# Cross-attention with a mixture of experts on one core: the order of the shift's store, of GpSimd's experts and layer norm, and the engine of the row statistics

## The chip, the core and the metric

The kernel runs on one core of a Trainium2 chip. A core has TensorE (PE in the profile; its weight loads are PEld), VectorE (DVE), ScalarE (ACT), GpSimd (POOL) and SyncE (SP), which here issues most of the DMAs. Each engine takes its instructions in the order of the program, and semaphores hold an instruction until others are done. The metric is the device time of one execution in microseconds; less is better.

## What is computed

`x` is 8 x 512 x 256. It goes through one cross-attention with 16 heads of 16 columns and then through a layer in which each row is handled by one expert of eight. Cut to what matters:

```python
q = decoded @ Wq.T + bq; k = encoded @ Wk.T + bk; v = encoded @ Wv.T + bv   # decoded = layernorm(x)
attn = softmax(einsum('bhqd,bhkd->bhqk', q, k))
y = einsum('bhqk,bhkd->bhqd', attn, v).reshape(B, Sq, D) + decoded
x = x + (y - mean(y)) * rsqrt(var(y) + 1e-5) * gamma + beta
t = layernorm(x); chosen = argmax(t @ gate_w.T)
x = x + t + expert_w[chosen] @ t
```

## The kernel before

All is float32, parts of it split into a high and a low half (float32r) so that products keep their precision. The work has three stages. In the first, up to about 107 us of the profiled execution, queries, keys and values of the eight batches are projected; queries and keys go to DRAM (`op_scr`), values stay in SBUF. The last stage, from about 513 us, loads the rows sorted by expert, normalizes them, multiplies them by their expert and stores them.

Between the two lies the **attention loop** of `GALL` = 32 periods, one for each batch and group of four heads. In period G each engine has its own list, written out by hand:

- TensorE makes plain scores of period G + 2 (`score`, L1322, 16 matmuls in eight units, one for each unit of two row tiles), the shifted and transposed scores of period G (`shifted`, L1432, 16 matmuls), the products with the values of period G - 1 (`attend`, L1446), and the gate's entry for row tile G - 4 (L1458, L1462).
- VectorE takes the row maxima of G + 2 (`row_maxima`, L945, eight), transposes the 32 columns of maxima (`transpose_max`, L951), brings the attention's result of G - 2 back to rows (`token_major`, L1029, L1032), and chooses the experts of a batch (`choose`, `settle`, in two periods of every four).
- ScalarE takes the exponentials (L824, 16), the high part of the next shift (`high_shift`, L755), copies the result out of PSUM (`take_zT`, L810) and the gate's entry (`take_entry`, L845), and makes the statistics for the layer norm of tile G - 3: `row_mean` (L830) and `row_square` (L836).
- GpSimd copies values (`copy_v`, L636), makes the shift's low part (`low_shift`, L580), adds beta to the residual (L642), does the layer norm of tile G - 3 (`y_scale`, L648 to L653, and `make_x1`, L659 to L664), adds the attention of tile G - 2 to its rows (`add_z`, L625, L630), and scatters the finished rows to DRAM (`scatter`, L670, four row tiles of a batch in two periods of every four). In periods 18, 19, 20, 21, 24 and 25 it also prepares the experts: `add_identity` (L677) and `cut_expert` (L684, L686). The statistics of the last four tiles come from VectorE (`ON_ACT`).
- SyncE loads queries and keys of period G + 3 (`load_op`, L459, eight DMAs), stores the shift of G + 1 (`store_shift`, L467), fetches it back as two extra rows of the query operand (`fetch_shift`, L475, four DMAs), and loads the residual rows (L515). The experts, 2 MB, are loaded by one DMA in period 17 (L522).

The **shift** is the negative row maximum that the softmax takes off. Its way is: row maxima of G + 1 (VectorE, in period G - 1), transposition, high part (ScalarE), low part (GpSimd), store and fetch (SyncE). The first shifted matmul of G + 1 waits for the fetch. A plain score's bank holds two units, so TensorE's unit n waits for the row maxima of unit n - 2, and a shifted score has three banks, freed by exponentials.

In the last stage ScalarE takes standard deviations for pairs of rows (`take_std`, L876), normalizes the pairs (`normalize`, L883) and makes high parts of their transposes (`high_xfT`, L891); VectorE makes the low parts (L1259), TensorE transposes (L1515) and multiplies (`mix`, L1301).

## Time and profile before

| | |
|---|---|
| median of 3 runs | 611.79 us (603.16 to 627.68) |
| profiled execution | 600.03 us, span 598.3 us |
| mean granted TensorE clock, profiled | 0.925 |
| busy: TensorE, VectorE, ScalarE, GpSimd | 509.2, 482.5, 420.5, 288.8 us |

The profile is one execution of its own. Busy times are those of instructions, and a matmul's end is modelled, so a busy TensorE isn't one at its peak. In a timeline a row is: start, duration, engine, line, operation, output<-input, count, and in brackets the idle time before it and what ended it. In the chain each row is a step of the work that ended last, with its start and its length.

### The profile page before, as it was taken

To read this page: it belongs to the slowest core of one execution; us is meant where nothing else is said; L and a number is where in the kernel's file an instruction comes from. 1 tells how busy PE (TensorE), PEld (TensorE's weight loads), DVE (VectorE), ACT (ScalarE), POOL (GpSimd) and SP (SyncE) were. 2 spreads that over 40 slices of the span, in tenths; PEclk is the share of its full clock that TensorE was granted. 3 is DMA by queue.
4 is the path that set the end of the run, shared out by engine and by line. 5 is a ranking of instruction groups with operands and counts; after the bars stand their busy time and mean duration, and the time that the engine had idled before them with its cause. 6 is when DMAs were issued, how large, how long until landed. Compare 5 with 4: busy or idle time off the path is not lost.

```text
span 598.3 us, 10794 instructions
## 1 busy us (share of the span) xinstructions
PE 509.2 (85%) x3052; PEld 275.0 (46%) x3052; DVE 482.5 (81%) x865; ACT 420.5 (70%) x881; POOL 288.8 (48%) x475
## 2 busy tenths in 40 slices
PE   4999998999999999999997979898999982087770
PEld 3888874433334444444433434343443332076660
DVE  6998877879989999999997778898898336468870
ACT  5556652578888989898887777888898971066650
POOL 9212313002454455555545494747763486117673
PEclk9999996589999999999999889999999996569996
DMA  8699983533363233334336333332340101326540
GB/s 266 223 323 349 316 271 118 141 99 82 94 157 82 73 88 111 92 81 121 95 84 191 98 95 85 98 86 70 105 121 15 32 19 62 95 83 175 154 129 31
DMA packets 62600, 74.94 MB, mean 125 GB/s; under 512 B 21966, under 2 KB 37710, under 8 KB 62288
## 3 DMA queue, kind: packets, MB, share of 16 engines
q1 hardware_dynamic: 59088, 65.86, 37.6%
q0 software_dynamic: 3456, 8.41, 4.0%
q8 instruction: 25, 0.41, 0.3%
q14 instruction: 31, 0.25, 0.1%
HBM read 46.95 MB, written 28.33 MB: 126 GB/s over the span
## 4 chain that ended last, share of the span: by engine, by line
PE 49%; DMA 13%; POOL 12%; DVE 8%; issue 7%; SPq 6%; ACT 3%; ACTq 0%; POOLq 0%; DVEq 0%
PE ps L1446 11%; PE ps L1322 11%; PE ps L1301 10%; PE ps L1432 9%; DMA sh_scr<-shift_parts 5%; DMA q_op<-sh_scr 5%; SPq L475 4%; POOL sorted_scr L670 3%; DVE row_max L945 2%; PE ps L1353 2%; DMA k_free<-sorted_scr 2%; PE ps L1515 1%; PE ps L1462 1%; PE ps L1358 1%; POOL rows L661 1%
## 5 line engine op out<-in xcount | busy, mean ns | idle before, releaser
L945 DVE TENSOR_REDUCE row_max<-ps 128x2 f32<-128x1024 f32 x256 | 305.4, 1211 | 42.3 <-PE ps L1322 40.7
L824 ACT ACTIVATE work<-ps 128x512 f32<-128x512 f32 x512 | 279.4, 600 | 51.9 <-PE ps L1432 47.6
L1432 PE MATMUL ps<-q_op,k_op 50*128 50x512 f32 x512 | 207.2, 468 | 19.9 <-DMA q_op<-sh_scr 16.5
L1322 PE MATMUL ps<-k_op,q_op 48*128 48x512 f32 x512 | 173.4, 462 | 4.0 <-DVE row_max L945 3.8
L1446 PE MATMUL ps<-work,v_aug 128*32 128x512 f32 x1024 | 138.1, 615 | 0.7 <-POOL v_aug L636 0.3
L1322 PEld LDWEIGHTS ps<-k_op,q_op 48*128 48x128 f32 x512 | 79.0, 197 | 118.8 <-DVE row_max L945 82.7
L1432 PEld LDWEIGHTS ps<-q_op,k_op 50*128 50x128 f32 x512 | 93.3, 192 | 73.5 <-ACT work L824 34.6
L720 POOL DMA_INDIRECT out<-q_free,work x40 | 39.4, 985 | 40.1 <-DVE q_free L1270 29.2
L648 POOL TENSOR_SCALAR rs<-mv 128x1 f32<-128x1 f32 x28 | 5.3, 191 | 108.1 <-ACT work L836 108.1
L576 POOL TENSOR_TENSOR experts_hi<-work,experts_hi 128x1024 fp32r<-128x1024 f32 x7 | 17.1, 2443 | 44.3 <-ACT experts_hi L761 44.3
L670 POOL DMA_INDIRECT sorted_scr<-rows,work x32 | 32.9, 1029 | 11.5 <-issue 7.5
L1029 DVE STREAM_TRANSPOSE zt<-zT 128x256 f32<-128x256 f32 x64 | 38.2, 602 | 0.0
L1446 PEld LDWEIGHTS ps<-work,v_aug 128*32 128x32 f32 x1024 | 21.0, 108 | 37.4 <-issue 34.1
L1301 PE MATMUL ps<-experts_hi,xfT_hi 128*128 x80 | 25.5, 319 | 13.0 <-ACT xfT_hi L891 8.3
L580 POOL TENSOR_TENSOR shift_parts<-maxT,shift_parts 128x32 fp32r<-128x32 f32 x32 | 8.2, 255 | 57.5 <-ACT shift_parts L755 57.5
L1515 PE MATMUL ps<-identity,work 128*128 128x128 f32 x80 | 13.3, 296 | 20.3 <-ACT work L883 20.3
L742 ACT ACTIVATE parts<-ps,bias_q 128x512 fp32r<-128x512 f32 x16 | 10.2, 685 | 25.5 <-PE ps L1301 25.5
L876 ACT ACTIVATE work<-work,eps 128x2 f32<-128x2 f32 x20 | 5.9, 295 | 30.4 <-DVE work L1231 29.0
L845 ACT ACTIVATE work<-ps 128x264 f32<-128x264 f32 (+4 forms) x34 | 13.1, 385 | 18.1 <-PE ps L1462 12.8
L1301 PE MATMUL ps<-xfT_lo,experts_hi 128*128 128x256 f32 x128 | 24.4, 292 | 0.0
L1301 PEld LDWEIGHTS ps<-experts_hi,xfT_hi 128*128 128x128 f32 x80 | 16.2, 202 | 17.6 <-issue 17.6
L642 POOL TENSOR_TENSOR weights<-weights,beta_bc 128x256 f32<-128x256 f32 x32 | 23.5, 735 | 0.0
(162 smaller groups left out, 823.8 us busy)
## 6 DMA issues: line engine op xcount, KB each, us to landing
op_scr<-parts SPq DMA_DIRECT2D x32, 512.0 KB, 4.0
q_op<-op_scr SPq DMA_DIRECT2D x64, 128.0 KB, 2.6
k_op<-op_scr SPq DMA_DIRECT2D x64, 128.0 KB, 2.8
k_free<-sorted_scr SPq DMA_DIRECT2D x40, 128.5 KB, 2.5
work<-in_ctxT SPq DMA_DIRECT2D x8, 512.0 KB, 5.5
work<-in_x SPq DMA_DIRECT2D x8, 512.0 KB, 5.9
q_op<-op_scr SPq DMA_DIRECT2D x64, 64.0 KB, 2.5
k_op<-op_scr SPq DMA_DIRECT2D x64, 64.0 KB, 2.8
```

The source lines that it names most:

```text
L475: sp.dma_start(q_op[row:row + 1, PAIRS * g:PAIRS * (g + 1), :].bitcast(F32).rearrange("x h (t a r) -> x (h t) a r", a=4, r=32), sh_scr[g % ...
L642: nc.gpsimd.tensor_tensor(x_res[T % XR], x_res[T % XR], beta_bc[:, :], ALU.add).then_inc(x_beta, 1)
L670: nc.gpsimd.indirect_dma_start(sorted_scr, bass.IndirectOffsetOnAxis(ap=dest[:, b % 2, t:t + 1], axis=0), rows[:, TT * b + t, :], None).th ...
L720: nc.gpsimd.indirect_dma_start(out_rows, bass.IndirectOffsetOnAxis(ap=out_at[:, i % RR:i % RR + 1], axis=0), results[i % RR], None, bounds ...
L824: nc.scalar.activation(probs[slot], st_bank("st", G, h, kt), ACT.Exp).then_inc(exp_done, 1)
L945: nc.vector.reduce_max(row_max[:, i, at:at + 2], mx_bank(G, unit), AX_X).then_inc(max_done, 1)
L1029: nc.vector.transpose(zt[:, i, half, :], zT[:, i, :].rearrange("p (a c) -> p c a", c=DH)[:, half]).then_inc(zt_done, 1)
L1301: ins = nc.tensor.matmul(dst, l, r, start=(n == 0), stop=(n == len(pairs) - 1))
L1322: ins = nc.tensor.matmul(mx_bank(G, unit)[:, second, :], q_op[rows_of, pair, qt * P:(qt + 1) * P], k_op[rows_of, pair, :], start=True, sto ...
L1432: nc.tensor.matmul(bank, k_op[rows_of, pair, kt * P:(kt + 1) * P], q_op[rows_of, pair, :], start=True, stop=True).then_inc(st_ready, 1)
L1446: ins = nc.tensor.matmul(ps[2 * DH * h:2 * DH * (h + 1), ZT_BANK, :], v_aug[:, G % 2, kt, h, :], probs[slot_of[G, h, kt]], start=(kt == 0) ...
L1515: ins = nc.tensor.transpose(ps[:, XFT_BANKS[i], at:at + P], xf[i][:, j, c * P:(c + 1) * P], identity[:, :])
```

## The change

Five things change. SyncE's loads for period G + 3 are split: the four query loads stay ahead of the shift's store, the four key loads move between store and fetch. GpSimd's order in a period becomes: values, low part of the shift, beta, an expert, the scatters, the layer norm, `add_z`; the experts are loaded and prepared one at a time in periods 17 to 24 and 18 to 25. The statistics of all tiles come from VectorE (`y_bn` behind the second row maxima, `y_aggr` behind the third), and ScalarE's two passes go. VectorE's transposition of the maxima of G + 2 moves to the end of period G, ahead of the next period's first row maxima, and ScalarE's high part from behind the fifth exponential of a period to behind the fourth. In the last stage ScalarE normalizes the first two pairs of rows each behind its own standard deviation, and takes the third one later. Definitions that fell away (`ON_ACT`, `unread`, `y_mean`) are left out:

```diff
@@ -450,10 +447,11 @@
-            def load_op(b, g):
+            def load_op(b, g, sides=(0, 1)):
 
                 m, h0 = g * HG // HH, g * HG % HH
-                for side, dst, loads in ((0, q_op, Q_LOADS), (1, k_op, K_LOADS)):
+                for side in sides:
+                    dst, loads = ((q_op, Q_LOADS), (k_op, K_LOADS))[side]
                     for par in range(2):
                         for first, end, start in loads:
                             sp.dma_start(dst[HALF * par + first:HALF * par + end, PAIRS * g:PAIRS * (g + 1), :].bitcast(F32),
@@ -501,11 +499,15 @@
                 else:
-                    if G + 3 < GALL:
+                    ahead = G + 3
+                    if ahead < GALL:
                         sp.wait_ge(st_ready, st_at["st", G - 1, HG - 1, TT - 1] + 1)
-                        load_op((G + 3) // NG, (G + 3) % NG)
+                        load_op(ahead // NG, ahead % NG, (0,))
                     if G + 1 < GALL:
                         store_shift(G + 1, (G + 1) % NG)
+                    if ahead < GALL:
+                        load_op(ahead // NG, ahead % NG, (1,))
+                    if G + 1 < GALL:
                         fetch_shift(G + 1, (G + 1) % NG)
@@ -517,9 +519,12 @@
-                if G == NT // 2 + 1:
-                    sp.wait_ge(v_aug_done, NT // 2)
-                    sp.dma_start(experts, expertT.rearrange("(c p) n -> p c n", p=P)).then_inc(experts_in, LOADS)
+                if NT // 2 + 1 <= G <= NT // 2 + E:
+                    e = G - NT // 2 - 1
+                    if e == 0:
+                        sp.wait_ge(v_aug_done, NT // 2)
+                    cols = slice(e * D, (e + 1) * D)
+                    sp.dma_start(experts[:, :, cols], expertT.rearrange("(c p) n -> p c n", p=P)[:, :, cols]).then_inc(experts_in, LOADS)
@@ -644,13 +649,10 @@
             def y_scale(T):
                 i = T % 2
                 pool.wait_ge(y_var, T + 1)
-                if T < ON_ACT:
-                    nc.gpsimd.tensor_scalar(rs3[:, i, 2:3], mv3[:, i, 1:2], 1.0 / D, EPS, ALU.mult, ALU.add).then_inc(y_eps, 1)
-                else:
-                    nc.gpsimd.tensor_scalar(rs3[:, i, 2:3], mv3[:, i, 1:2], EPS, None, ALU.add).then_inc(y_eps, 1)
-                    nc.gpsimd.tensor_scalar(rs3[:, i, 1:2], mv3[:, i, 0:1], -1.0, None, ALU.mult).then_inc(y_rstd, 1)
+                nc.gpsimd.tensor_scalar(rs3[:, i, 2:3], mv3[:, i, 1:2], EPS, None, ALU.add).then_inc(y_eps, 1)
+                nc.gpsimd.tensor_scalar(rs3[:, i, 1:2], mv3[:, i, 0:1], -1.0, None, ALU.mult).then_inc(y_rstd, 1)
                 pool.wait_ge(y_eps, T + 1)
-                nc.gpsimd.tensor_tensor(rs3[:, i, 0:1], rs3[:, i, 2:3], neg_half[:, 0:1], ALU.pow).then_inc(y_rstd, 2 if T < ON_ACT else 1)
+                nc.gpsimd.tensor_tensor(rs3[:, i, 0:1], rs3[:, i, 2:3], neg_half[:, 0:1], ALU.pow).then_inc(y_rstd, 1)
@@ -670,17 +672,13 @@
-            def add_identity(c):
-                if c == 0:
...
             def cut_expert(e):
+                pool.wait_ge(experts_in, LOADS * (e + 1))
+                for c in range(KC):
+                    diagonal = experts[:, c, e * D + c * P:e * D + (c + 1) * P]
+                    nc.gpsimd.tensor_tensor(diagonal, diagonal, identity[:, :], ALU.add).then_inc(experts_added, 1)
+                pool.wait_ge(experts_added, KC * (e + 1))
                 cols = slice(e * D, (e + 1) * D)
-                if e == 0:
-                    pool.wait_ge(experts_added, KC)
                 nc.gpsimd.tensor_copy(experts_hi[:, :, cols], experts[:, :, cols]).then_inc(experts_high, 1)
                 pool.wait_ge(experts_high, e + 1)
                 nc.gpsimd.tensor_tensor(experts_lo[:, :, cols], experts[:, :, cols], experts_hi[:, :, cols].bitcast(F32),
@@ -693,21 +691,20 @@
                     low_shift(G + 1, (G + 1) % 2)
                 if G >= 1:
                     add_beta(G - 1)
+                if NT // 2 + 2 <= G < NT // 2 + 2 + E:
+                    cut_expert(G - NT // 2 - 2)
+                if G >= 10 and G % 4 in (2, 3) and G < GALL - 1:
+                    scatter((G - 10) // 4, range(2 * (G % 4 - 2), 2 * (G % 4 - 2) + 2))
                 if 3 <= G < GALL - 1:
                     y_scale(G - 3)
                     make_x1(G - 3)
                 if G >= 2:
                     add_z(G - 2)
-                if G in (18, 19):
-                    add_identity(G - 18)
-                if 20 <= G and G % 4 < 2 and G < 28:
-                    for e in range(2):
-                        cut_expert(2 * ((G - 20) // 4 * 2 + G % 4) + e)
                 if G >= GALL - 2:
                     y_scale(G - 2)
                     make_x1(G - 2)
-                if G >= 10 and G % 4 in (2, 3):
-                    scatter((G - 10) // 4, range(2 * (G % 4 - 2), 2 * (G % 4 - 2) + 2))
+                if G == GALL - 1:
+                    scatter((G - 10) // 4, (2, 3))
@@ -823,18 +820,6 @@
-            def row_mean(T):
-                act.wait_ge(y_done, T + 1)
...
-                nc.scalar.activation(unread, normed[:, T, :], ACT.Copy, scale=-1.0 / D, accum_out=rs3[:, T % 2, 1:2]).then_inc(y_mean, 1)
...
-            def row_square(T):
-                act.wait_ge(y_mean, T + 1)
...
-                nc.scalar.activation(unread, normed[:, T, :], ACT.Square, bias=rs3[:, T % 2, 1:2], accum_out=mv3[:, T % 2, 1:2]).then_inc(y_var, 1)
@@ -845,18 +830,15 @@
             for G in range(GALL):
-                soon = G in (0, GALL - 2)
                 for i in range(HG):
                     for j in range(TT):
                         exponent(*score_of(G, i, j)[1:])
-                        if G + 1 < GALL and i == (0 if soon else 1) and j == 0:
+                        if G + 1 < GALL and i == 0 and j == (3 if G else 0):
                             high_shift(G + 1, (G + 1) % 2)
                     for n in entries_in(G, i):
                         take_entry(n)
                     if G == GALL - 1 and i == 1:
                         take_zT(G - 1)
-                    if 3 <= G < GALL - 1 and i in (0, 2):
-                        (row_mean, row_square)[i // 2](G - 3)
                 if 1 <= G < GALL - 1:
                     take_zT(G - 1)
@@ -890,11 +872,11 @@
-            for q in range(3):
+            for q in range(2):
                 take_std(q)
-            normalize(0)
-            normalize(1)
+                normalize(q)
             high_xfT(0)
+            take_std(2)
             for q in range(PQ):
                 if q + 1 < PQ:
@@ -1036,8 +1018,7 @@
             def y_aggr(T):
-                dve.wait_ge(y_stats, T + 1 - ON_ACT)
-                dve.wait_ge(u_done, T - 1)
+                dve.wait_ge(y_stats, T + 1)
                 if T >= 2:
                     dve.wait_ge(y_rstd, 2 * (T - 1))
                 carry_wait_dve()
@@ -1113,16 +1094,20 @@
                 for unit in range(2 * HG):
                     if G + 2 < GALL:
                         row_maxima(G + 2, G % 2, unit)
-                    if unit == 0 and G >= 1:
-                        transpose_max(G + 1, (G + 1) % 2)
                     if unit == 0 and G >= 9 and G % 4 == 1:
                         choose(b, 4)
+                    if unit == 1 and G >= 3:
+                        y_bn(G - 3)
+                    if unit == 2 and G >= 3:
+                        y_aggr(G - 3)
                     if unit in (3, 4, 5) and G >= 2:
                         token_major(G - 2, unit - 3)
                     if unit >= 4 and G >= 8 and G % 4 == 0:
                         choose(b, unit - 4)
                     if unit >= 5 and G >= 9 and G % 4 == 1:
                         settle(b, unit - 5)
+                if G + 2 < GALL:
+                    transpose_max(G + 2, G % 2)
```

SyncE's order in one period of the loop (`q_op` and `k_op` are the operands, `sh_scr` the shift in DRAM, `weights` the residual's buffer), before:

```order
L459 DMA q_op<-op_scr 16x2x512
L459 DMA q_op<-op_scr 32x2x512
L459 DMA q_op<-op_scr 16x2x512
L459 DMA q_op<-op_scr 32x2x512
L459 DMA k_op<-op_scr 32x2x512
L459 DMA k_op<-op_scr 16x2x512
L459 DMA k_op<-op_scr 32x2x512
L459 DMA k_op<-op_scr 16x2x512
L467 DMA sh_scr<-shift_parts 128x2x32
L475 DMA q_op<-sh_scr 1x32x32 x4
L515 DMA weights<-in_x 128x256
```

and now, in period 17, with the first piece of the experts (`v_all` is the place where they come to lie):

```order
L457 DMA q_op<-op_scr 16x2x512
L457 DMA q_op<-op_scr 32x2x512
L457 DMA q_op<-op_scr 16x2x512
L457 DMA q_op<-op_scr 32x2x512
L465 DMA sh_scr<-shift_parts 128x2x32
L457 DMA k_op<-op_scr 32x2x512
L457 DMA k_op<-op_scr 16x2x512
L457 DMA k_op<-op_scr 32x2x512
L457 DMA k_op<-op_scr 16x2x512
L473 DMA q_op<-sh_scr 1x32x32 x4
L517 DMA weights<-in_x 128x256
L527 DMA v_all<-in_expertT 128x2x256
```

The store stands four DMAs earlier, and the same four stand between it and the fetch.

GpSimd's order in period 18, from the shift's low part on (`rs` and `mv` are the statistics, `rows` the rows of the tile), before:

```order
L580 TENSOR_TENSOR shift_parts<-maxT,shift_parts 128x32
L642 TENSOR_TENSOR weights<-weights,beta_bc 128x256
L648 TENSOR_SCALAR rs<-mv 128x1
L653 TENSOR_TENSOR rs<-rs,neg_half 128x1
L659 TENSOR_SCALAR rows<-rows,rs 128x256
L661 TENSOR_TENSOR rows<-rows,gamma_bc 128x256
L664 TENSOR_TENSOR rows<-rows,weights 128x256
L625 TENSOR_TENSOR z_sb<-zt,recip 128x256
L630 TENSOR_TENSOR rows<-rows,z_sb 128x256
L677 TENSOR_TENSOR v_all<-v_all,identity 128x8x128
L670 DMA sorted_scr<-rows,work 33792x257 x2
```

and now:

```order
L585 TENSOR_TENSOR shift_parts<-maxT,shift_parts 128x32
L647 TENSOR_TENSOR weights<-weights,beta_bc 128x256
L679 TENSOR_TENSOR v_all<-v_all,identity 128x128 x2
L682 CAST experts_hi<-v_all 128x2x256
L684 TENSOR_TENSOR experts_lo<-v_all,experts_hi 128x2x256
L672 DMA sorted_scr<-rows,work 33792x257 x2
L652 TENSOR_SCALAR rs<-mv 128x1
L653 TENSOR_SCALAR rs<-mv 128x1
L655 TENSOR_TENSOR rs<-rs,neg_half 128x1
L661 TENSOR_SCALAR rows<-rows,rs 128x256
L663 TENSOR_TENSOR rows<-rows,gamma_bc 128x256
L666 TENSOR_TENSOR rows<-rows,weights 128x256
```

Expert and scatters stand ahead of the layer norm, which has one instruction more; `add_z` (not shown in the second fence) is last.

VectorE's order from one transposition of maxima to the next, before:

```order
L951 STREAM_TRANSPOSE maxT<-row_max 128x32
L945 TENSOR_REDUCE row_max<-ps 128x2 x3
L1029 STREAM_TRANSPOSE zt<-zT 128x256
L945 TENSOR_REDUCE row_max<-ps 128x2
L1029 STREAM_TRANSPOSE zt<-zT 128x256
L945 TENSOR_REDUCE row_max<-ps 128x2
L1032 RECIPROCAL recip<-zt 128x16
L945 TENSOR_REDUCE row_max<-ps 128x2 x3
L951 STREAM_TRANSPOSE maxT<-row_max 128x32
```

and now:

```order
L933 STREAM_TRANSPOSE maxT<-row_max 128x32
L927 TENSOR_REDUCE row_max<-ps 128x2 x2
L1018 BN_STATS bn<-rows 128x6
L927 TENSOR_REDUCE row_max<-ps 128x2
L374 MEMSET tiny 128x1
L1025 BN_AGGR mv<-bn 128x2
L927 TENSOR_REDUCE row_max<-ps 128x2
L1011 STREAM_TRANSPOSE zt<-zT 128x256
L927 TENSOR_REDUCE row_max<-ps 128x2
L1011 STREAM_TRANSPOSE zt<-zT 128x256
L927 TENSOR_REDUCE row_max<-ps 128x2
L1014 RECIPROCAL recip<-zt 128x16
```

Three short instructions are new, and of the eight row maxima between two transpositions the last now stands ahead of its transposition, none of the next period with it.

## Rows read from the trace of the kernel before

**Rows 1.** The page's slices, 40 equal ones: granted TensorE clock in tenths.

```profile
PEclk9999996589999999999999889999999996569996
```

**Rows 2.** Stretches: length; busy us of PE, PEld, DVE, ACT, POOL; clock; DMA.

```profile
107.08:141.85 34.77, 33.02 (x162) 14.71 (x161) 29.54 (x31) 25.80 (x52) 3.28 (x8) 0.77 0.41 110
141.85:314.09 172.24, 168.21 (x1057) 71.23 (x1055) 162.30 (x208) 153.91 (x345) 85.36 (x157) 1.00 0.36 98
314.09:442.18 128.09, 116.42 (x710) 49.92 (x711) 108.90 (x139) 102.82 (x231) 81.53 (x128) 0.95 0.36 102
442.18:466.14 23.96, 22.52 (x146) 9.80 (x146) 21.69 (x31) 20.50 (x47) 12.62 (x22) 1.00 0.24 64
```

**Rows 3.** Waits of the whole span: who waited for whom, total us, times, longest.

```profile
POOL rs L648 <- ACT work L836: 108.1, 28, 5.6
...
PE ps L1432 <- DMA q_op<-sh_scr: 16.5, 15, 3.9
```

**Rows 4.** The chain that ended last, 246 to 320 us: start, length, step.

```profile
272.17 3.20 DMA sh_scr<-shift_parts
...
277.49 1.96 DMA q_op<-sh_scr
279.49 0.49 PE ps L1432
...
296.87 1.57 DMA sh_scr<-shift_parts
...
318.51 6.45 DMA sh_scr<-shift_parts
```

**Rows 5.** GpSimd's timeline, period 20.

```profile
345.72 2.38 POOL L677 TENSOR_TENSOR v_all<-v_all,identity 128x1024 f32<-128x1024 f32 x1
...
350.99 0.27 POOL L580 TENSOR_TENSOR shift_parts<-maxT,shift_parts 128x32 fp32r<-128x32 f32 x1
```

**Rows 6.** TensorE's timeline, the start of period 19.

```profile
329.20 0.79 PE L1432 MATMUL ps<-q_op,k_op 50*128 50x512 f32 x1 [3.92 <-DMA q_op<-sh_scr]
```

**Rows 7.** VectorE's timeline, one period from row maxima to row maxima.

```profile
270.38 2.36 DVE L945 TENSOR_REDUCE row_max<-ps 128x2 f32<-128x1024 f32 x2
273.00 1.23 DVE L945 TENSOR_REDUCE row_max<-ps 128x2 f32<-128x1024 f32 x1 [0.26 <-PE ps L1322]
274.15 0.60 DVE L1029 STREAM_TRANSPOSE zt<-zT 128x256 f32<-128x256 f32 x1
274.67 1.18 DVE L945 TENSOR_REDUCE row_max<-ps 128x2 f32<-128x1024 f32 x1
...
278.97 2.58 DVE L945 TENSOR_REDUCE row_max<-ps 128x2 f32<-128x1024 f32 x2 [0.16 <-PE ps L1322]
...
282.13 1.23 DVE L945 TENSOR_REDUCE row_max<-ps 128x2 f32<-128x1024 f32 x1 [0.46 <-PE ps L1322]
```

**Rows 8.** VectorE's timeline in the first stage: statistics of four tiles of the same shape.

```profile
16.79 1.39 DVE L912 BATCH_NORM_STATS2 bn<-work 128x6 f32<-128x256 f32 x4
...
18.32 0.28 DVE L916 BATCH_NORM_AGGREGATE mv<-bn 128x2 f32<-128x6 f32 x3
```

**Rows 9.** SyncE's timeline at the start of the loop.

```profile
98.62 0.36 SPq L467 DMA_DIRECT2D sh_scr<-shift_parts  x1
...
102.81 2.91 SPq L475 DMA_DIRECT2D q_op<-sh_scr  x4
```

**Rows 10.** ScalarE's timeline, end of the loop and start of the last stage.

```profile
493.56 0.60 ACT L810 ACTIVATE zT<-ps 128x512 f32<-128x512 f32 x1
...
517.91 0.30 ACT L876 ACTIVATE work<-work,eps 128x2 f32<-128x2 f32 x1 [12.89 <-DVE work L1231]
...
522.76 0.30 ACT L876 ACTIVATE work<-work,eps 128x2 f32<-128x2 f32 x1 [2.38 <-DVE work L1231]
```

**Rows 11.** The chain, 455 us to the end.

```profile
495.47 1.12 DVE zt L1029 x2
...
526.88 2.92 PE ps L1301 x12
```

More of the change, by code:

```diff
@@ L212, in xattn_ffn_kernel @@
         off[0] = 8192 + (SLOTS - LOW) * S
-        unread = work[:, 16384 - D:16384]
         x_res = [weights[:, i // KC, i % KC, :] for i in range(XR)]
```

10 lines of the change are left out of this document (removed).

## The prediction

> **What bounds the kernel now.** I read the page's slices first, then the span by stretches, then the waits, then the chain, and last the timelines of single engines. In the slices the granted TensorE clock stands at 0.9 or more all through the attention loop but for one slice near its middle [rows 1]. By stretches the loop falls into parts of very different pace [rows 2]: each stretch begins with the first shifted matmul of a period (L1432), so its length over its periods is a pace. Periods 3 to 17 take 172.24 us, 11.48 each; periods 18 to 27 take 128.09 us, 12.81 each; periods 28 and 29 take 23.96, 11.98 each. VectorE is busy 10.8 us in a period of all three parts (162.30 / 15, 108.90 / 10, 21.69 / 2). So the slow part has no more work, it waits.
>
> The waits name two things [rows 3]: GpSimd stands 108.1 us, 28 times, until ScalarE's row_square is done, and TensorE stands 16.5 us for the shift rows that a DMA puts into q_op. The chain shows how these hang together [rows 4]. Period 15 starts at 279.49, which is when the fetch that was issued last at 277.49 has landed; the store before it took 3.20 us, behind the eight query and key loads of the same queue. Another store took 1.57 us, and the one behind the 2 MB load of the experts 6.45 us. In period 20 GpSimd adds identities at 345.72, then scatters, and comes to the next shift's low part at 350.99 [rows 5]: it had waited for row_square, did the layer norm, and then 5 us of other work stood ahead of the shift. The price is high: TensorE waits 3.92 us at the start of period 19, and the first matmul then takes 0.79 us where that of period 15 took 0.49 [rows 4, 6]. The stretch's clock is 0.95 against 1.00 [rows 2].
>
> So two things bound the loop, by turns: the shift's way (row maxima, transposition, high, low, store, fetch), and VectorE with TensorE in step. What is VectorE's own need? From 270.38 to 282.13 one period of it passes [rows 7], 11.75 us; it waits 0.26, 0.16 and 0.46 us in the rows, and a pair of row maxima takes 2.58 instead of 2.36, 0.22 more. 10.65 us are its own.
>
> **The change part by part.** *Statistics to VectorE.* ScalarE loses two passes a period. VectorE gains, in 28 periods, one bn_stats, one memset and one bn_aggr. Four bn_stats of the same shape take 1.39 us in a row, and three aggregations 0.28 [rows 8]: with 0.41 for one alone each further bn_stats is (1.39 - 0.41) / 3 = 0.33 us, and memset with bn_aggr I estimate at 0.13. Together 0.46, and 10.65 + 0.46 = 11.11 us. Two periods in four carry the choosing and placing of experts on top; from VectorE's mean of 10.8 busy against these 10.65 I estimate 0.2 for it: 11.3. Below this no gain is possible; above it comes what two engines in step lose to each other, and I allow 0.15, less than the waits above (0.26 + 0.16 + 0.46 + 0.22 = 1.10), since an engine that bounds waits less. So 11.45 a period. The ends: 11.2 (the new work falls into its waits) and 11.9 (nothing overlaps, all waits but half stay).
>
> A rule of the Trainium skill would make it dearer. A zt transposition takes 0.60 us from 274.15, yet the next row_max starts at 274.67 [rows 7], 0.08 before it ends. VectorE: DVE Perf Modes, section "The DRAIN you can't avoid", says that the next operation doesn't start until the pipe is empty, with an exception for instructions that aren't held. By the strict form a period would gain 0.2 us more and the sum 5 to 6; the row goes with the exception.
>
> The new wait is in VectorE's order: bn_stats waits for GpSimd's add_z of a period earlier, and behind it stand the row maxima that TensorE waits for. It costs nothing while GpSimd is through by then. Its layer norm no longer waits for row_square near the period's end but for bn_aggr behind the third row_max, so it has some 5 us more of the 11. *Experts and scatters first, one expert in each of periods 18 to 25.* GpSimd now waits less and its long work fills the gap in front of the layer norm, so the shift's low part finds it free. In periods 18 to 27, which hold all eight experts, it is busy 81.53 us [rows 2], 8.2 each; the four that hold an expert and two scatters I estimate near 11, just what a period has.
>
> *The shift's way.* The transposition moves ahead of one row_max (1.2 us) and high_shift ahead of one exponential; the low part comes about 0.9 us earlier in a period. Against that, four key loads now stand between store and fetch. Their price is in the start of the loop, where a store at 98.62 is followed by eight loads and the fetch begins at 102.81 [rows 9], 4.19 us later: 0.41 for the store and eight times 0.47. Four make 0.41 + 1.88 = 2.29 instead of the bare landing of 1.57, so +0.7 us. And the loads don't hold the fetch up: the first shifted matmul is at 107.08 [rows 2], 4.27 us after the fetch began; in period 15 it was 279.49 - (272.17 + 3.20) = 4.12 [rows 4]. So the bare way gains 0.2 us, no more; but the store no longer stands behind key loads (3.20, rows 4), and the queue's 2 MB (6.45) goes in eight pieces of 256 KB. The way ends about 10.3 us after the period began, under 11.45.
>
> *Sum of the loop:* periods 3 to 29 take 172.24 + 128.09 + 23.96 = 324.3 us now and 27 x 11.45 = 309.2 then: -15.1 (ends -22 and -3). Periods 0 to 2 take 34.77 [rows 2]; at 11.1 each they would take 33.4: -1.4.
>
> *End of the loop.* VectorE's last transposition of zT starts at 495.47 [rows 11], though ScalarE copied its input from 493.56 on for 0.60 [rows 10]: 1.3 us late, because VectorE began this tail behind GpSimd's late layer norm. GpSimd's tail starts earlier now: -1.3 (ends 0 and -2). *Expert stage.* Now three std come before the first normalize: 517.91 is the first, 522.76 the third [rows 10]. In the new order the first rows are normalized right behind their own std. The first mix, at 526.88 [rows 11], then hangs on VectorE's low part, which stands behind the third std: 522.76 + 0.7 for the scales + 0.7 for the low part = 524.2. -2.6 (ends 0 and -2.7: nothing if loads of rows bound the stage later).
>
> *Total:* 600.0 - 15.1 - 1.4 - 1.3 - 2.6 = 579.6 us, against the profiled execution. That one is below all three runs shown (603.16 to 627.68, median 611.79); in the median's measure, by the same ratio, 591. What makes runs differ may well be DMA landings on the shift's way, which would matter less then, so I take 585, between the two.
>
> **The rivals.** *A, VectorE takes it back* (18%). For it: it is in step with TensorE and now has 11.3 of 11.45. Against: its 1.1 us of waits a period. At 11.9 the loop gives only 3.0, the sum is 591.7, in the middle measure 597. *B, GpSimd stays late* (8%): in the periods with expert and scatter its 11 us overrun, VectorE stands at bn_stats, and periods 18 to 27 stay at 12.81. The loop then gives 1.5, the sum is 593, and 599 in the middle measure. Against: it waits 108 us now. *C, the fetch comes too late: slower* (11%). If the key loads hold the fetch's small packets, the shift's way grows from 10.3 us. It decides from 1.2 us on, at 11.5; with 3 us it is 13.3 in every period, 27 x (13.3 - 12.0) = +35, less the 5.3 elsewhere: 630. For it: landings of stores behind loads vary from 1.57 to 6.45. Against: the start of the loop, where twice as many loads did nothing. *D, nothing changes* (5%): the way isn't shortened and what waits go, VectorE fills: 600 to 605.
>
> **How the numbers follow.** The forecast holds 58%, its own range 572 to 596. With A and B the range ends at 603, below at 571 (the loop's -22 and the rest, in the profile's measure); C and most of D stay outside. A measurement can tell about 2%, 12 us, from no change: 599.5 is the border. The forecast's 58, half of A (9) and 1 of B make 0.68 faster; the rest of A, 7 of B and 4 of D make 0.20 the same; C and 1 of D make 0.12 slower.
>
> **What would show it.** Right: TensorE's wait for DMA q_op<-sh_scr under 5 us; GpSimd's wait for ScalarE gone; periods 18 to 27 like the others, at 11.3 to 11.6; VectorE's busy time in a period up by half a microsecond; the first mix 2 to 3 us sooner after the first std. Wrong: VectorE waiting for GpSimd at bn_stats (B); the chain going through the fetch in every period (C); TensorE's weight loads waiting much longer for row_max (A).

## The result, and the profile after

The changed kernel takes 580.54 us (median of four runs, 578.5 to 581.16). The kernel before, run beside it, takes 619.73 (603.16 to 629.24). The ratio is 0.9551, with a 95% interval of 0.9428 to 0.9673: faster, by 3 to 6%. The profiled execution has 580.82 us against 600.03. Runs of the kernel before differ with the granted clock in them (0.925 on average in one of 602.21 us, 0.846 in one of 638.1), so the ratio compares undisturbed runs alone (for the kernel before 603.16 and 611.79 us), and a time below is the median of such runs, with their number, unless every run is named.

The PEclk line of the page, 40 slices of the span, in tenths of the full clock, and under it the share of the chain that ended last by engine, of the kernel before and then of the changed one:

```profile
PEclk9899999559999999999999999999999997589996
PE 49%; DMA 13%; POOL 12%; DVE 8%; issue 7%; SPq 6%; ACT 3%; ACTq 0%; POOLq 0%; DVEq 0%
PE 73%; issue 6%; DVE 5%; SPq 5%; DMA 4%; ACT 3%; POOL 2%; ACTq 0%; POOLq 0%; DVEq 0%
```

The dip in the middle of the loop [rows 1] is gone; those at the loop's start and behind its end stay. The chain goes through TensorE for 73% of the span where it was 49%, and through DMAs and GpSimd for 4% and 2% where it was 13% and 12%. The stretches that answer [rows 2]: length, busy time and instructions of each engine, clock, share of the DMA engines, GB/s. The first is periods 0 to 2, then 3 to 17, 18 to 27, and 28 and 29:

```profile
108.00:145.74 37.74, 36.06 (x160) 16.23 (x161) 28.98 (x30) 25.96 (x52) 3.28 (x8) 0.67 0.37 102
145.74:315.30 169.56, 168.31 (x1057) 72.93 (x1055) 166.80 (x251) 140.07 (x285) 91.58 (x175) 1.00 0.37 101
315.30:429.11 113.81, 112.90 (x712) 49.27 (x710) 111.92 (x171) 93.72 (x191) 88.83 (x155) 1.00 0.41 117
429.11:451.89 22.78, 22.70 (x146) 10.02 (x145) 22.43 (x38) 18.76 (x39) 11.05 (x23) 1.00 0.20 51
```

Periods 3 to 17 now take 11.30 us, 18 to 27 take 11.38, 28 and 29 take 11.39: one pace, where there were three. Periods 3 to 29 take 306.15 us instead of 324.3. But periods 0 to 2 take 37.74 and not 34.77. The waits of the whole span (engine and tile, what it waits for: us in total, times, longest), beside [rows 3]:

```profile
POOL rs L652 <- DVE mv L1025: 19.5, 15, 1.4
POOL shift_parts L585 <- ACT shift_parts L752: 95.9, 28, 14.4
PE ps L1417 <- DMA q_op<-sh_scr: 2.2, 3, 1.5
DVE bn L1018 <- POOL rows L635: 12.6, 2, 8.0
PEld ps L1307 <- DVE row_max L927: 97.0, 133, 1.7
```

TensorE's 16.5 us for the shift rows have become 2.2. GpSimd no longer waits for ScalarE's sums, 108.1 us in 28; it waits 19.5 us for VectorE's, and stands ready for the shift's high part, which is to say early. VectorE waits for GpSimd at bn_stats only twice, both in the tail, from 463 us on. From period 30's start to the end of the span there are 579.03 - 451.89 = 127.14 us; before there were 598.25 - 466.14 = 132.11.

So against the working sum: start of the loop +0.9, periods 0 to 2 +3.0, periods 3 to 29 -18.1, the rest -5.0. Together -19.2 us of span.

### The profile page after: what moved, and what is told of

Same layout as the page of the kernel before. It is cut to its first block, busy times and chain, and to the rows that moved or that the text cites. A ratio compares the mean times of both kernels' runs of the same rounds, so it can differ in the third digit from the quotient of the medians.

```text
span 579.0 us, 10761 instructions
## 1 busy us (share of the span) xinstructions
PE 507.1 (88%) x3052; PEld 275.7 (48%) x3052; DVE 490.4 (85%) x949; ACT 394.7 (68%) x769; POOL 298.0 (51%) x517
## 4 chain that ended last, share of the span: by engine, by line
PE 73%; issue 6%; DVE 5%; SPq 5%; DMA 4%; ACT 3%; POOL 2%; ACTq 0%; POOLq 0%; DVEq 0%
PE ps L1431 21%; PE ps L1307 19%; PE ps L1417 14%; PE ps L1286 10%; PE ps L1338 2%; PE ps L1447 2%; PE ps L1443 2%; SPq L457 2%; DMA k_free<-sorted_scr 2%; PE ps L1355 1%; SPq L473 1%; ACT xfT_hi L873 1%; PE ps L1343 1%; DMA work<-in_x 1%; DMA q_op<-sh_scr 1%
## 5 line engine op out<-in xcount | busy, mean ns | idle before, releaser
L927 DVE TENSOR_REDUCE row_max<-ps 128x2 f32<-128x1024 f32 x256 | 305.8, 1201 | 18.2 <-PE ps L1307 15.8
L821 ACT ACTIVATE work<-ps 128x512 f32<-128x512 f32 x512 | 274.6, 603 | 62.5 <-PE ps L1417 61.3
L1307 PE MATMUL ps<-k_op,q_op 48*128 48x512 f32 x512 | 182.0, 463 | 4.8 <-DVE row_max L927 4.4
L672 POOL DMA_INDIRECT sorted_scr<-rows,work x32 | 32.9, 1028 | 15.1 <-issue 7.5
L630 POOL TENSOR_TENSOR z_sb<-zt,recip 128x256 f32<-128x256 f32 x30 | 18.7, 622 | 23.2 <-DVE recip L1014 23.0
L830 ACT ACTIVATE work<-ps 128x264 f32<-128x264 f32 (+4 forms) x34 | 13.1, 385 | 17.2 <-PE ps L1447 12.4
L1018 DVE BATCH_NORM_STATS2 bn<-rows 128x6 f32<-128x256 f32 x32 | 13.3, 417 | 12.7 <-POOL rows L635 12.6
```

The costliest lines, as they stand in the source:

```text
L630: nc.gpsimd.tensor_tensor(z_sb[:, i, :, :], zt[:, i, :, 0:DH], recip[:, i, :].rearrange("p (c a) -> p c a", a=1).broadcast_to([P, DH, DH]) ...
L672: nc.gpsimd.indirect_dma_start(sorted_scr, bass.IndirectOffsetOnAxis(ap=dest[:, b % 2, t:t + 1], axis=0), rows[:, TT * b + t, :], None).th ...
L821: nc.scalar.activation(probs[slot], st_bank("st", G, h, kt), ACT.Exp).then_inc(exp_done, 1)
L927: nc.vector.reduce_max(row_max[:, i, at:at + 2], mx_bank(G, unit), AX_X).then_inc(max_done, 1)
L1307: ins = nc.tensor.matmul(mx_bank(G, unit)[:, second, :], q_op[rows_of, pair, qt * P:(qt + 1) * P], k_op[rows_of, pair, :], start=True, sto ...
```

## The experiments

A difference of a few us between two times needs the traces beside it. In those of the changed kernel and its variants, periods 0 to 2 take 34.94 to 43.27 us and what lies behind period 29 takes 126.5 to 136.9, and most of the edits below touch neither. The changed kernel itself was timed once, and the experiments later, in four groups on three chips.

**1. What sets 11.30 us a period?** TensorE is busy 168.31 of 169.56 us, VectorE 166.80, and the prediction had named VectorE. First, VectorE relieved.

```diff
-    nc.vector.bn_stats(bn3[:, T % 2, :], normed[:, T, :])
+    nc.vector.bn_stats(bn3[:, T % 2, :], normed[:, T, 0:32] if T < NT - 4 else normed[:, T, :])
```

> The changed kernel with VectorE relieved: bn_stats reads 32 of a tile's 256 columns in tiles 0 to 27 (their statistics are those of the 32 columns alone), so VectorE has about 0.3 us less in each of the periods 3 to 30, nothing else moves. In the changed kernel's trace VectorE is busy 166.80 of the 169.56 us of periods 3 to 17 and TensorE 168.31, and a period takes 11.30 us. Theory T (TensorE's own matmuls set the 11.30): the periods stay at 11.30 and the time within 1 us of the changed kernel's 580.5. Rival V (VectorE sets it, as the prediction had it): 11.0 a period, about 8 us sooner, 572.

581.8 us (581.1 to 582.4, four runs), theory T's number: nothing gained. The statistics' line between 150 and 420 us (instructions; busy, mean ns), of the changed kernel and then of this one, and last this one's periods 3 to 17:

```profile
L1018 DVE BATCH_NORM_STATS2 bn<-rows 128x6 f32<-128x256 f32 x24 | 10.0, 417 | 0.0
```

```profile
L1018 DVE BATCH_NORM_STATS2 bn<-rows 128x6 f32<-128x32 f32 x24 | 4.4, 183 | 0.0
```

```profile
146.91:316.72 169.81, 168.52 (x1057) 72.86 (x1055) 165.72 (x252) 140.33 (x285) 91.77 (x175) 1.00 0.36 99
```

VectorE's bn_stats lost 0.23 us a period (its busy time only 0.07), and the period stays at 169.81 / 15 = 11.32. VectorE is not the bound. Then TensorE, by shorter scores for the maxima, alone and with VectorE's relief:

```diff
-    ins = nc.tensor.matmul(mx_bank(G, unit)[:, second, :], q_op[...], k_op[rows_of, pair, :], ...)
+    keys = slice(0, 448) if G >= 4 else slice(0, S)
+    ins = nc.tensor.matmul(mx_bank(G, unit)[:, second, keys], q_op[...], k_op[rows_of, pair, keys], ...)
```

> The changed kernel with TensorE relieved: from period 4 on the scores that only serve the row maximum are computed for 448 of 512 keys (the maximum's last 64 columns are left from earlier heads, so the shift is a little off), 16 matmuls a period an eighth shorter; VectorE's reductions still read the whole bank. Sixteen matmuls of about 0.21 us by the spacing of the starts in the trace, an eighth of it is 0.43 us a period. Theory T: TensorE falls to about 10.9 and VectorE's own work, 11.12 us a period on average, is the next bound: 11.1 a period, about 5 us sooner, 575. Rival V: the periods stay at 11.30, 580.

> Both reliefs at once: VectorE about 0.3 us and TensorE about 0.43 us less a period. Theory T: the two floors stand near each other (11.30 for TensorE, 11.12 for VectorE), so only both together pay in full: about 10.85 a period, 12 us sooner, 568. Rival V: the same as with VectorE relieved alone (11.0, 572), since TensorE is not the bound. A third bound (the three banks of shifted scores between TensorE and ScalarE) would leave all three kernels at 11.30.

580.2 us (three runs, 575.2 to 581.5), and 577.9 with both (575.3 to 579.9, four). The plain period went from 11.30 to 11.23 in either kernel. Alone that is rival V's 580; both together are at neither 568 nor 572. An eighth off these 16 matmuls bought 0.07 us and not 0.43. It doesn't clear TensorE, because a score and a shifted matmul start within 0.01 us of each other in many places of the changed kernel's trace and the longer of the two stayed at 512. So the next kernel cuts the matmuls with the values, which the trace shows in blocks of eight by themselves:

```profile
249.32 0.50 PE L1307 MATMUL ps<-k_op,q_op 48*128 48x512 f32 x1
249.32 0.50 PE L1417 MATMUL ps<-q_op,k_op 50*128 50x512 f32 x1
250.94 1.07 PE L1431 MATMUL ps<-work,v_aug 128*32 128x512 f32 x8
```

```diff
-    ... matmul(ps[2 * DH * h:2 * DH * (h + 1), ZT_BANK, :], v_aug[:, G % 2, kt, h, :], probs[slot_of[G, h, kt]], ...
+    queries = slice(0, 448) if 4 <= G < GALL - 4 else slice(0, S)
+    ... matmul(ps[2 * DH * h:2 * DH * (h + 1), ZT_BANK, queries], v_aug[:, G % 2, kt, h, :], probs[slot_of[G, h, kt]][:, queries], ...
```

> TensorE relieved in another way: the matmuls with the values stream 448 of 512 queries in periods 4 to 27 (the sums of the other 64 queries are left from earlier), and VectorE's bn_stats reads 32 of 256 columns as in the run with VectorE relieved. With eight of them in 1.06 us (two groups of four that run together) an eighth less is about 0.1 us a head, 0.4 us a period. Shorter scores had paid 0.07 us a period only; they run side by side with the shifted ones, which stayed at 512. Theory T (TensorE's own matmuls set the 11.30): about 10.9 in periods 4 to 27, 10 us sooner, 570 to 572. Rival: another wait holds 11.30, 578 to 582.

575.5 us (573.4 to 577.7, four runs), 6.3 less than with VectorE's relief alone; periods 3 to 29 take 298.1 us instead of 305.8. Its periods 3 to 17 and 18 to 27:

```profile
144.61:310.18 165.57, 162.56 (x1056) 71.14 (x1054) 164.43 (x253) 140.96 (x286) 92.25 (x176) 1.00 0.38 103
310.18:420.06 109.88, 108.22 (x711) 48.38 (x711) 108.76 (x169) 93.27 (x190) 87.96 (x153) 1.00 0.44 121
```

Periods take 11.04 and 10.99 (about 10.9 in most where nothing is chosen, as expected), and now VectorE is the busier: 164.43 of 165.57. TensorE's own matmuls set 11.30; VectorE, relieved, stands 0.3 us behind. The cut of TensorE without VectorE's relief was not run. The time fell by less than the 10 us expected: periods 13 and 17, which also place a batch's rows, take 11.24 and 12.00, and VectorE is busy all through them.

**2. The statistics alone, and undone.** First the kernel before with nothing but bn_stats and bn_aggr on VectorE for all tiles:

```diff
-    if 3 <= G < GALL - 1 and i in (0, 2):
-        (row_mean, row_square)[i // 2](G - 3)
+    if unit == 1 and G >= 3: y_bn(G - 3)
+    if unit == 2 and G >= 3: y_aggr(G - 3)
```

> The kernel before with one part of the change alone: the statistics of all tiles by bn_stats and bn_aggr on VectorE, after the second and third row maximum of a period; the orders on SyncE and GpSimd, the 2 MB transfer and the times of the shift stay as before. Theory: GpSimd's wait for ScalarE (108.1 us in 28 in the kernel before) goes, so the low part of the shift is no longer behind a late layer norm: periods 18 to 27 fall from 12.81 to about 11.8, periods 3 to 17 from 11.48 by 0.1 at most, since there the late store behind eight loads stays: about 10 us less than the kernel before. Rival (the orders matter, the statistics do not): 3 us or less.

The four runs took 597.37, 602.81, 607.84 and 613.38 us, and seven of the kernel before beside them 611.29 to 631.46. By the medians of these (605.33 and 616.06) it gains 11 us, as the theory has it; the two quickest, against the quickest of the kernel before at other times (602.21 and 603.81), gain 3, the rival's number. The times don't settle it. In the profiled execution (602.81) periods 3 to 29 take 321.15 us where the 600.03 execution of the kernel before took 324.3. Its periods 18 and 19 (length, TensorE busy, clock, DMA, GB/s):

```profile
317.10:332.00 14.90, 11.42 (x72) 0.98 0.66 196
332.00:350.91 18.91, 18.91 (x71) 0.50 0.25 66
```

Behind the 2 MB transfer TensorE waits 3.4 us for the shift, and the whole next period then runs at clock 0.50 with TensorE busy throughout. Periods 21 to 27 fall from 12.17 us to 11.51 and periods 3 to 17 take 1.6 us less together, so GpSimd's lateness did shrink; periods 18 to 20, with the transfer, which was left, take 3.6 us more. The opposite, the changed kernel with the sums on ScalarE again:

```diff
+    if 3 <= G < GALL - 1 and i in (0, 2):
+        (row_mean, row_square)[i // 2](G - 3)
-    if unit == 1 and G >= 3: y_bn(G - 3)
-    if unit == 2 and G >= 3: y_aggr(G - 3)
```

> The changed kernel with one part undone: the two sums of the layer norm's statistics are ScalarE's again (two instructions of about 0.5 us a period in tiles 0 to 27), VectorE has none of them. Theory (the 11.30 is set by TensorE and ScalarE together, by way of three banks of shifted scores: ScalarE is busy 9.36 of 11.30 us, and TensorE waits for it in places): ScalarE's 1.0 us more shows in part, periods of 11.5 to 11.8, about 586 to 594. Rival (TensorE alone sets 11.30, and ScalarE has 1.9 us of room): 580 within 2 us. Rival (VectorE sets it): sooner than the changed kernel by about 8 us.

579.5 us (577.3 to 581.4, four runs): the second outcome, nothing lost. Periods 3 to 17:

```profile
142.00:312.04 170.04, 168.30 (x1057) 72.84 (x1055) 162.91 (x208) 153.75 (x346) 85.76 (x157) 1.00 0.37 101
```

ScalarE is busy 153.75 us instead of 140.07 and VectorE 162.91 instead of 166.80, and the period is 11.34. GpSimd's wait for the sums is back (instructions; busy, mean ns; idle time before them and what ended it):

```profile
L656 POOL TENSOR_SCALAR rs<-mv 128x1 f32<-128x1 f32 x28 | 5.4, 192 | 100.0 <-ACT work L839 99.7
```

Yet the shift's low part comes 3.5 us after the start of a period, as in the changed kernel: the expert and the scatters now stand ahead of the layer norm that waits, and no longer behind it. Once the other parts are there, it does not matter whose the statistics are. It also rules out that TensorE and ScalarE together set the 11.30.

**3. SyncE's order undone.**

```diff
-    load_op(ahead // NG, ahead % NG, (0,))
+    load_op(ahead // NG, ahead % NG)
     store_shift(G + 1, (G + 1) % NG)
-    load_op(ahead // NG, ahead % NG, (1,))
     fetch_shift(G + 1, (G + 1) % NG)
```

> The changed kernel with one part undone: SyncE issues all eight loads, queries and keys, before the store of the shift, as before. In the changed kernel's trace of the period at 247.16 the four key loads take 1.87 us of SyncE between the store (250.98) and the fetch (253.32), and the store of 1.6 us has landed by then: the split only fills the time of the store's flight. Issued ahead of the store the key loads end at about 250.7, before the shift is there. Theory: the split is worth nothing, 580 within 2 us, periods at 11.30. Rival (the prediction's: the store has to wait behind the loads' bytes, 1.6 us becomes 3.2): 0.5 us a period come back, about 590 or more.

584.5 us (582.7 to 590.0, four runs). Both numbers missed, by the time: some 4 us, not none and not ten. The trace shows less. SyncE's issues in one period of the changed kernel (start, us, line, tiles, count) show why it is little:

```profile
250.98 0.38 SPq L465 DMA_DIRECT2D sh_scr<-shift_parts  x1
251.40 1.87 SPq L457 DMA_DIRECT2D k_op<-op_scr  x4
253.32 2.75 SPq L473 DMA_DIRECT2D q_op<-sh_scr  x4
```

The key loads fill the time that the store needs to land (1.6 us). In the profiled execution of the kernel without the split (590.02 us), periods 3 to 29 take 307.70 us, 1.6 more, most of it in period 5 (12.41 us, 1.04 of it idle). What lies behind period 29 takes 8.1 us more than in the changed kernel, and there the clock fell (1.00 in the changed kernel's same stretch):

```profile
463.47:475.00 11.53, 10.45 (x51) 0.65 0.00 0
```

No edit acts there, so 1.6 us is what the trace shows for the split, and whether the rest of the 4 is its doing stays open.

**4. The experts in one transfer again.**

```diff
-    if NT // 2 + 1 <= G <= NT // 2 + E: ...   # 256 KB, one expert
+    if G == NT // 2 + 1:
+        sp.wait_ge(v_aug_done, NT // 2)
+        sp.dma_start(experts, expertT.rearrange("(c p) n -> p c n", p=P)).then_inc(experts_in, LOADS)
```

> The changed kernel with one part undone: the experts' 2 MB come in one transfer in period 17 instead of 256 KB in each of eight periods; GpSimd still cuts one expert a period. In the kernel before, periods 18 and 19 took 15.11 and 13.17 us, and with the statistics alone moved 14.90 and 18.91. Theory: the shift's store and fetch wait behind 2 MB whatever else is early, two periods 4 to 10 us longer together and nothing else: 585 to 590. Rival: the shift is early enough now that the transfer is hidden, within 1.5 us of 580.5.

588.3 us (585.3 to 591.5, three runs), as the theory had it. The chain (start, us, what), and then the two periods as windows:

```profile
319.54 5.83 DMA sh_scr<-shift_parts
327.49 2.68 DMA q_op<-sh_scr
```

```profile
315.71:330.21 14.50, 11.42 (x71) 1.00 0.71 216
330.21:342.57 12.36, 12.35 (x70) 0.86 0.36 106
```

The store of 32 KB takes 5.83 us, as it took 6.45 before [rows 4]. TensorE waits 3.0 us at the period's end. The next period has no wait at all and still is 1.06 us too long, at clock 0.86. All of this kernel's 5.3 us in periods 3 to 29 stand in periods 18 and 19 but 1.1.

**5. GpSimd's order undone.**

```diff
     y_scale(G - 3); make_x1(G - 3); add_z(G - 2)
+    cut_expert(G - NT // 2 - 2)        # stood ahead of y_scale
+    scatter((G - 10) // 4, ...)        # stood ahead of y_scale
```

> The changed kernel with one part undone: in a period GpSimd does its layer norm and the sum of the heads first, then the expert's cut, and the scatters last, as before. Theory: the copy of the values at the start of GpSimd's next round, which the attend matmuls wait for (0.32 us at 248.29 in the changed kernel), and the low part of the shift come later by what now stands behind the sum of the heads: about 2.5 us of scatters in two periods of four from period 10, and an expert's cut of about 3 us in periods 18 to 25. Some 14 periods longer by 1.5 us on average: about 600, and 11.30 in periods 3 to 9. Rival: GpSimd has room (busy 7.8 of 11.4 us in periods 18 to 27), at most 2 us.

The four runs took 582.15, 594.92, 601.4 and 602.01 us: one at the rival's number, three near the theory's 600, but not by the theory's way. In the trace (of the 601.4 run) periods 10 to 18, five of them with scatters, take 11.28 to 11.47 us as in the changed kernel, so late scatters alone cost nothing steadily; the loss is in two stalls, each behind a period with an expert and scatters, and in what follows them. This shows in the timelines of GpSimd, SyncE and TensorE (whose wait stands in brackets), and then in periods 19 to 21:

```profile
332.46 0.96 POOL L672 DMA_INDIRECT sorted_scr<-rows,work  x1 [0.30 <-issue]
333.79 0.26 POOL L585 TENSOR_TENSOR shift_parts<-maxT,shift_parts 128x32 fp32r<-128x32 f32 x1
334.12 0.38 SPq L465 DMA_DIRECT2D sh_scr<-shift_parts  x1
334.54 3.14 SPq L457 DMA_DIRECT2D k_op<-op_scr  x4
337.72 2.75 SPq L473 DMA_DIRECT2D q_op<-sh_scr  x4
341.89 0.79 PE L1415 MATMUL ps<-q_op,k_op 50*128 50x512 f32 x1 [2.90 <-DMA q_op<-sh_scr]
```

```profile
327.54:341.89 14.35, 11.42 (x71) 1.00 0.31 84
341.89:360.80 18.91, 18.91 (x71) 0.50 0.35 98
360.80:373.91 13.11, 13.11 (x77) 0.81 0.33 95
```

The low part comes behind an expert's cut and two scatters, at 6.25 us of its period (327.54 to 333.79; 3.50 in the changed kernel, 250.66 in the period at 247.16). Here the key loads also took 3.14 us to issue instead of 1.87; in the changed kernel's period 21 they took 3.16 and TensorE did not wait. In period 23 the low part is as late (6.26 us), the key loads take 2.07, and TensorE waits 1.78 us, so lateness alone is enough for a wait. The wait of 2.90 us cost 2.9 us itself, and 7.6 and 1.8 in the next two periods against 11.30, by the clock: four times the wait. That the other two long runs had the same stalls is likely by their mean clocks (0.908 and 0.899, with 0.899 in the traced one), and not shown.

**6. The shift's early cut undone.**

```diff
-    if G + 1 < GALL and i == 0 and j == (3 if G else 0):
+    if G + 1 < GALL and i == (0 if G in (0, GALL - 2) else 1) and j == 0:
         high_shift(G + 1, (G + 1) % 2)
...
+    if unit == 0 and G >= 1:
+        transpose_max(G + 1, (G + 1) % 2)
-    if G + 2 < GALL:                    # at the period's end
-        transpose_max(G + 2, G % 2)
```

> The changed kernel with one part undone: the row maxima of the period after next are transposed after the first reduction of the next period and not at this period's end, and ScalarE cuts the shift after the fifth exponential and not the fourth (about 1.2 and 0.6 us later). In the changed kernel's trace of the period at 247.16 the fetch's last issue ends at 256.1 and the next period begins at 258.47: with some 2 us of flight the fetch has about 0.4 us to spare. Theory: the fetch lands 1 to 1.5 us too late, periods of 11.5 to 12.5 us, 587 to 610, most of what the change gave. Rival (what counts is GpSimd and the transfers, the shift is early enough without this): within 2 us of 580.5.

580.8 us (580.2 to 582.8, four runs): the rival holds. Its trace is of a longer execution, 590.66 us; periods 3 to 29 take 308.88 us in it, 2.7 more, and periods 0 to 2 take 5.5 more. It has TensorE's waits for the shift at 4.1 us in 8 times between 150 and 460 us, the longest 0.9, and no fall of the clock behind them.

**7. The three cheap parts undone together**, by the edits of 3, 6 and the second of 2.

> The three parts that cost little when each was undone by itself are undone together: SyncE's eight loads ahead of the store, the statistics on ScalarE, the transposition and the cut of the shift at their old places. What is left of the change is the experts' transfer in eight pieces, GpSimd's order and ScalarE's order in the last stage. Theory A (those carry the gain, the three are worth little even together): periods of 11.3 to 11.5 without one over 12.5, no fall of the granted clock between periods 3 and 29, 580 to 590. Theory B (the three cover for each other: each leaves the fetch of the shift early enough by itself, together they do not): GpSimd waits for ScalarE's sums again, the shift's fetch lands after the period's start by 0.5 us or more, periods of 11.5 to 12.5, and stalls of 3 us that the clock follows: 593 to 610.

588.6 us (584.7 to 589.9, four runs), within theory A's range, but not for its reason alone: periods 3 to 29 take 311.79 us, period 20 takes 13.51 with a fall of the clock to 0.87, and GpSimd waits for ScalarE again:

```profile
POOL rs L654 <- ACT work L837: 80.4, 24, 4.7
```

Of the 18.1 us, the experts' pieces and GpSimd's order bring 324.3 - 311.79 = 12.5, the other three together 5.6. Alone they cost 1.6 (SyncE), -0.3 (statistics) and 2.7 (the shift), so they cover for one another only a little.

**8. Work for TensorE ahead of the loop.** Can the slow clock of periods 0 and 1 be avoided?

```diff
+    for _ in range(2 if known(G) and G < 2 else 1):
         ins = nc.tensor.matmul(mx_bank(G, unit)[:, second, :], q_op[...], k_op[...], start=True, stop=True)
```

> The changed kernel with the score matmuls for the maxima of groups 0 and 1, ahead of the loop, issued twice each into the same bank, so that TensorE does more between 88 and 108 us, where the granted clock falls to 0.50. Theory (the clock falls for want of work on TensorE there, and its late return is what makes periods 0 and 1 take 11.57 and 15.51): the clock stays near 1.00, the two periods take about 23.5 us together instead of 27.1, about 3.5 us sooner, 577. Rival: the clock falls all the same, the doubled matmuls at half speed (1.2 us a pair) hold VectorE's reductions up by about 1 us in each of eight units: 5 us or more later.

585.0 us (582.9 to 587.9, four runs): the rival. In the profiled execution, a longer one of 599.1 us, the clock fell earlier, and the loop began at 116.89 instead of 108.00:

```profile
88.00:90.00 2.00, 0.72 (x4) 0.95 0.11 42
90.00:92.00 2.00, 2.00 (x5) 0.50 1.00 381
...
140.00:142.00 2.00, 2.00 (x14) 0.75 0.00 0
```

The 1.3 us in which TensorE waits for VectorE at 88 to 90 were not filled by this, since the doubled matmuls wait for the same reductions. What would hold the clock there was not found.

## Why the prediction was right, and where it was wrong

The forecast was 585 us, faster. By the profile's own measure the sum was 579.6, and the profiled execution has 580.8. The terms fit less well than the total, and that it came within 1.2 us is luck: against the forecast the loop's periods 3 to 29 are 3.0 us better and the rest behind them 1.1, periods 0 to 2 are 4.4 worse and the way to the loop 0.9.

*The mechanism, the shift's way.* Right. TensorE's wait for the fetch is gone (2.2 us), so is GpSimd's for ScalarE, and periods 18 to 27 run like the others. What carries it is the experts' transfer and GpSimd's order (experiments 4, 5 and 7). Of the statistics the prediction expected a part of this, because GpSimd's long wait was for them. What moving them alone gives, 3 or 11 us, is open; in the changed kernel moving them back costs nothing, though 99.7 us of the wait return. If that long wait mattered, then while an expert and scatters stood behind it.

*The loop's floor, 11.45.* Off by 0.15, and the step that failed is "VectorE's own need". It put VectorE at 11.3 and allowed 0.15 for two engines in step. VectorE's busy time is 11.12 (166.80 / 15), up by 0.30 and not by half a microsecond; the records of the new operations add up to 0.417 + 0.176 + 0.059 = 0.65 us against 0.46 priced, but they lie partly over one another and over their neighbours'. The floor is TensorE's, 11.30, and VectorE's gain or loss of 0.2 us moves nothing (experiment 1). The sign stood in [rows 2]: TensorE was busy 168.21 / 15 = 11.21 us a period already before, more than VectorE's 10.8, and the prediction did not divide it. So -18.1 where -15.1 was forecast. The rule of the Trainium skill, VectorE: DVE Perf Modes, section "The DRAIN you can't avoid", was weighed there; by its strict form VectorE would have needed 0.2 us more a period, which stays about at TensorE's 11.30 and would hardly have shown. The new rows go with its exception:

```profile
251.23 0.42 DVE L1018 BATCH_NORM_STATS2 bn<-rows 128x6 f32<-128x256 f32 x1
251.57 1.21 DVE L927 TENSOR_REDUCE row_max<-ps 128x2 f32<-128x1024 f32 x1
```

The reduction starts 0.08 us before bn_stats ends.

*What a stall costs.* In the slices [rows 1] the prediction saw one below 0.9 in the loop; the line has two at 0.8 near the middle, and two at the loop's start, at 0.5 and 0.8. It counted waits, and saw the slow first matmul behind one. It did not count the period after. In the kernel before, periods 18 to 21:

```profile
314.09:329.20 15.11, 11.19 (x71) 0.95 0.63 190
329.20:342.37 13.17, 13.16 (x71) 0.80 0.34 102
342.37:357.02 14.65, 11.41 (x72) 0.93 0.26 76
357.02:370.14 13.12, 13.12 (x75) 0.82 0.30 85
```

Two periods of 13.1 without a wait, at clock 0.80 and 0.82, are 3.7 us over 11.30 that belong to the waits of 3.92 and 3.20 us ahead of them. Since whole periods were put against 11.45, the term came out right nevertheless. What it left out is how far such a period can go: 18.91 us is possible too (experiments 2 and 5). That the runs differ "by DMA landings" is not the whole story: a landing that is late enough is followed by the clock, and the clock also differs between executions where no landing is late (periods 0 to 2). The measured ratio of 0.9551 is better than the profile's 0.968 because the profiled execution of the kernel before, at 600.0, was the quickest of its five. Taking 585, between two measures, moved the forecast away from the better number.

*Periods 0 to 2.* Wrong in sign: -1.4 was forecast, +3.0 came. The failed step is the plain "at 11.1 each" (33.3 us, not 33.4): it counts on the full clock, where [rows 2] had 0.77 in this stretch. Two-microsecond windows of the changed kernel, then of the kernel before, show when the clock comes back:

```profile
122.00:124.00 2.00, 2.00 (x12) 0.50 0.02 5
132.00:134.00 2.00, 2.00 (x16) 0.79 0.03 8
```

```profile
122.00:124.00 2.00, 2.00 (x12) 0.77 0.34 96
124.00:126.00 2.00, 2.00 (x15) 1.00 0.11 16
```

In the one it is at full speed from 133, in the other from 123 us; TensorE is busy in all of these windows. Period 1 takes 15.51 and 12.72 us by that. It is not the change: with the parts of 2, 3 and 6 undone, which puts these periods back into the old order, period 1 takes 15.62, in the kernel before with the statistics alone 15.51, and in the changed kernel with the sums on ScalarE 13.14; over all the traces it goes from 12.72 to 17.34. What decides between the two returns stays open.

*Behind the loop.* -5.0 for the -3.9 forecast, from these rows (the chain with VectorE's last transposition of zT and TensorE's first mix, and ScalarE's timeline with the copy that the transposition reads and the first std):

```profile
479.62 1.10 DVE zt L1011 x2
...
508.29 2.92 PE ps L1286 x12
```

```profile
478.86 0.60 ACT L807 ACTIVATE zT<-ps 128x512 f32<-128x512 f32 x1 [0.26 <-PE ps L1431]
...
501.86 0.30 ACT L858 ACTIVATE work<-work,eps 128x2 f32<-128x2 f32 x1 [12.96 <-DVE work L1216]
```

From period 30's start the transposition comes after 27.73 us instead of 29.33, -1.6 for -1.3; it now starts 0.16 us behind its copy, not 1.3, as the prediction had it. From the first std to the first mix it is 6.43 us instead of 8.97 [rows 10, 11], -2.5 for -2.6. The last 0.8 lie in steps that nothing was forecast for.

*The rivals.* A fell with experiment 1, though its sign came in part: TensorE's weight loads wait 97.0 us for row maxima, and 82.7 before. B: bn_stats waits for GpSimd nowhere ahead of the tail. C: behind period 1 TensorE waits for the fetch once, 0.2 us; the shift's way fails when something else in the queue is large (experiment 4) or GpSimd is late (experiment 5).

## What to carry to other kernels

Price a stall of TensorE with the period that follows it: by the rows here a wait of 3 to 4 us cost 4 to 13. Before crediting a long wait, ask which part alone removes the stall at the bound; here 100 of 108 us of waiting could come back at no cost, and one 2 MB transfer and the order of GpSimd's work brought 12.5 of the loop's 18.1 us. When two engines are both busy 98% of the time or more, shorten each by a little and see which one the period follows.

## What the runs showed of the hardware

A wait of 2.9 to 3.9 us on TensorE in the loop was followed by a granted clock of 0.50 to 0.86 over the next period in every trace that has one (clock after it: 0.80 and 0.82 in the kernel before, 0.50, 0.86 and 0.50 in experiments 2, 4 and 5). In experiment 5 a shorter one (period 23, 13.24 us with 11.41 busy) was followed by 17.72 us at 0.54; after 13.02 us with 11.41 busy, in period 22 of the kernel before, the clock stayed at 1.00. The fall shows in the period after the wait, in which TensorE has no idle time at all. A long wait is not needed: in period 20 of experiment 7 (13.51 us, clock 0.87) TensorE's longest wait is 0.44 us, it is busy 1.36 us between 346 and 348, and between 350 and 352 the clock is 0.50. Where the border lies no run here shows.

Shortening one of two matmuls that run side by side bought 0.07 us of an expected 0.43; shortening the ones that stand in blocks by themselves bought 0.43 in the plain periods.
